# A chunked attention and expert block: state's delta behind the values, second layer's units reordered

## The edit

- The values of chunk n are computed directly behind the keys and projections, in C and DB in place of C and B.
- The delta comes behind them, in B in place of DB, and now waits for the projection in B to have been read. ScalarE copies the values over the old ones only once the delta has been computed.
- The transposed normed rows go to a quarter of FB in place of DB, and no longer wait for the delta to be added.
- The second layer's units come in the order 1, 2, 0 in place of 2, 1, 0, in EB, C and B in place of C, EB and DB; only unit 2 waits for the value copy.
- VectorE takes the norm ahead of adding the delta. The first two steps of the key diagonal stand ahead of the norm, its last step behind the delta.
- ScalarE takes the transposed rows between the two halves of the values.

```diff
@@ -195,11 +195,11 @@
         G_PARTS = 2
         LAG = 1
         FIRST_BANKS = [(C, FB, B)] * (NCH - 2) + [(C, DB, B), (bank[0], bank[1], EB)]
-        SECOND_BANKS = [(DB, EB, C)] * (NCH - 2) + [(C, DB, B), (bank[0], DB, B)]
-        ORDER, ORDER2 = (2, 0, 1), (2, 1, 0)
+        SECOND_BANKS = [(B, EB, C)] * (NCH - 2) + [(C, DB, B), (bank[0], DB, B)]
+        ORDER, ORDER2 = (2, 0, 1), [(1, 2, 0)] * (NCH - 2) + [(2, 1, 0)] * 2
         KEY_BANK = [bank[0]] + [A] * (NCH - 1)
-        VALUE_BANKS = [(EB, bank[1])] + [(C, B)] * (NCH - 1)
-        X1_BANK = [DB] * (NCH - 1) + [A]
+        VALUE_BANKS = [(EB, bank[1])] + [(C, DB)] * (NCH - 1)
+        X1_TURNED = [FB[:, 3 * P:4 * P]] * (NCH - 1) + [A[:, 0:P]]
         TURN_Y_BANKS = [(A, EB)] * (NCH - 1) + [(A, bank[0])]
 
         def first_count(c, u):
@@ -208,7 +208,7 @@
 
         def second_count(c, u):
 
-            return NU * c + ORDER2.index(u) + 1
+            return NU * c + ORDER2[c].index(u) + 1
 
         def unit_chunk(U):
 
@@ -428,12 +428,12 @@
                         pe.wait_ge(at_ready, 2 * (k + 1) + 2)
                     for h in (14, 15):
                         for half in HALVES:
-                            nc.tensor.matmul(DB[half, (h - 14) * DE:(h - 14) * DE + VW], kf[:, h, half], v1[:, h, :],
+                            nc.tensor.matmul(B[half, (h - 14) * DE:(h - 14) * DE + VW], kf[:, h, half], v1[:, h, :],
                                              start=(h == 14), stop=True, skip_group_check=True)
                     for g in range(4):
                         for j in range(4):
                             h, c = 4 * g + j, REST0 + g * DE
-                            mm = nc.tensor.matmul(DB[32 * j:32 * j + 32, c:c + VW], kf[:, h, P:KFW], v1[:, h, :],
+                            mm = nc.tensor.matmul(B[32 * j:32 * j + 32, c:c + VW], kf[:, h, P:KFW], v1[:, h, :],
                                                   start=False, stop=True, skip_group_check=True)
                     mm.then_inc(dl_done, 1)
 
@@ -463,9 +463,9 @@
                 def turn_x1(k):
 
                     pe.wait_ge(x1_ready, k + 1)
-                    if k < LAST:
-                        pe.wait_ge(dl_ready, k + 1)
-                    nc.tensor.transpose(X1_BANK[k][:, 0:P], x1_all[:, k], ident).then_inc(x1t_done, 1)
+                    if k == 0:
+                        pe.wait_ge(qk_ready, 8)
+                    nc.tensor.transpose(X1_TURNED[k], x1_all[:, k], ident).then_inc(x1t_done, 1)
 
                 def route(k):
 
@@ -559,18 +559,17 @@
                         if unit_chunk(U) == k and U != 4:
                             pe.wait_ge(at_ready, 2 * n + 1)
                             project_unit(U, FB if U == 6 else B)
+                    values(n, 0)
+                    values(n, 1)
+                    pe.wait_ge(qk_ready, min(k + 8, 4 * NGRP + 1) if k else 7)
                     grow_delta(k)
-                    values(n, 0)
-                    pe.wait_ge(qk_ready, min(k + 8, 4 * NGRP + 1) if k else 7)
-                    values(n, 1)
                     if k:
                         bias2(c)
                     turn_x1(k)
                     if k:
+                        second(c, 1)
                         pe.wait_ge(v_ready, 2 * n + 1)
                         second(c, 2)
-                        second(c, 1)
-                        pe.wait_ge(x1t_ready, k + 1)
                         pe.wait_ge(dl_ready, k + 1)
                         second(c, 0)
                 pe.wait_ge(steady_ready, 1)
@@ -682,6 +681,8 @@
                 def take_values(n, u):
 
                     act.wait_ge(v_done, 2 * n + u + 1)
+                    if n:
+                        act.wait_ge(dl_done, n)
                     nc.scalar.activation(v1[:, 8 * u:8 * u + 8, 0:DV], VALUE_BANKS[n][u][:].rearrange("p (h e) -> p h e", e=DV),
                                          ACT.Copy).then_inc(v_ready, 1)
 
@@ -700,7 +701,7 @@
                 def take_turned_x1(k):
 
                     act.wait_ge(x1t_done, k + 1)
-                    nc.scalar.activation(x1T[:, k % 2], X1_BANK[k][:, 0:P], ACT.Copy).then_inc(x1t_ready, 1)
+                    nc.scalar.activation(x1T[:, k % 2], X1_TURNED[k], ACT.Copy).then_inc(x1t_ready, 1)
                     if k:
                         act.wait_ge(l1_done, NU * k)
                     act.wait_ge(x1t_ready, k + 1)
@@ -811,8 +812,8 @@
                     take_values(n, 0)
                     if k == 0:
                         take_unit(6, FB)
+                    take_turned_x1(k)
                     take_values(n, 1)
-                    take_turned_x1(k)
                     if k:
                         second_products(c)
                     if n < LAST:
@@ -899,7 +900,7 @@
                                                    in1=mask.unsqueeze(1).broadcast_to([P, 8, P]),
                                                    op0=ALU.add, op1=ALU.mult).then_inc(at_ready, 1)
 
-                def key_diagonal(n):
+                def key_differences(n):
 
                     kb = KEY_BANK[n][:, 0:NH * DK].rearrange("p (h i) -> p h i", i=DK)
                     dve.wait_ge(k2_ready, n + 1)
@@ -910,6 +911,10 @@
                     step(nc.vector.scalar_tensor_tensor(out=kdiag[:], in0=kb, scalar=2.0,
                                                         in1=ksum[:].unsqueeze(2).broadcast_to([P, NH, DK]),
                                                         op0=ALU.mult, op1=ALU.subtract))
+
+                def key_squares(n):
+
+                    kb = KEY_BANK[n][:, 0:NH * DK].rearrange("p (h i) -> p h i", i=DK)
                     if n:
                         dve.wait_ge(dl_done, n)
                     nc.vector.tensor_tensor(kf[:, :, 0:DK], kdiag[:], kb, ALU.mult).then_inc(kd_ready, 1)
@@ -917,9 +922,9 @@
                 def add_delta(k):
 
                     dve.wait_ge(dl_done, k + 1)
-                    nc.vector.tensor_tensor(st[:, 14:16, 0:DE], DB[:, 0:2 * DE].rearrange("p (h e) -> p h e", e=DE),
+                    nc.vector.tensor_tensor(st[:, 14:16, 0:DE], B[:, 0:2 * DE].rearrange("p (h e) -> p h e", e=DE),
                                             st[:, 14:16, 0:DE], ALU.add)
-                    rest = DB[:, REST0:REST0 + NG * DE].rearrange("p (g e) -> p g e", e=DE)
+                    rest = B[:, REST0:REST0 + NG * DE].rearrange("p (g e) -> p g e", e=DE)
                     for e in range(2):
                         last = nc.vector.scalar_tensor_tensor(out=sx[:, :, e, :], in0=rest, scalar=block[e], in1=sx[:, :, e, :],
                                                               op0=ALU.mult, op1=ALU.add)
@@ -1008,6 +1013,8 @@
                 def add_bias2(c):
 
                     dve.wait_ge(b2_done, c + 1)
+                    if c < LAST - 1:
+                        dve.wait_ge(x1t_ready, c + 2)
                     if c and c < LAST:
                         dve.wait_ge(y_ready, c)
                     prod = prod2 if c < LAST else prod1
@@ -1062,7 +1069,8 @@
                         take_query_unit(0, 5, slice(P, GRP))
                     normalize(k, 0)
                     if k == 0:
-                        key_diagonal(0)
+                        key_differences(0)
+                        key_squares(0)
                     if k:
                         choose(c)
                     if c >= 1:
@@ -1089,12 +1097,12 @@
                     if k:
                         hidden_low(c)
                     add_residual(k)
-                    if k == 0:
-                        key_diagonal(n)
+                    if n < LAST:
+                        key_differences(n)
+                    norm(k)
                     add_delta(k)
-                    norm(k)
-                    if k and n < LAST:
-                        key_diagonal(n)
+                    if n < LAST:
+                        key_squares(n)
                     if k:
                         add_bias2(c)
                     if k:
@@ -1283,11 +1291,11 @@
 
                 def second_weights(u):
 
-                    if u == ORDER2[0]:
+                    if u == ORDER2[0][0]:
                         pool.wait_ge(in_w2, 16)
                     cols = slice(u * EU * D, (u + 1) * EU * D)
                     nc.gpsimd.tensor_copy(w2_hi[:, cols], w2_raw[:, cols]).then_inc(w2_hi_ready, 1)
-                    pool.wait_ge(w2_hi_ready, ORDER2.index(u) + 1)
+                    pool.wait_ge(w2_hi_ready, ORDER2[0].index(u) + 1)
                     nc.gpsimd.tensor_tensor(w2_lo[:, cols], w2_raw[:, cols], w2_hi[:, cols], ALU.subtract).then_inc(w2_lo_ready, 1)
 
                 nc.gpsimd.memset(k2[:, :, DK:2 * NA:NA], 1.0).then_inc(init_g, 1)
@@ -1311,7 +1319,7 @@
                     if k == 0:
                         for u in ORDER:
                             first_weights(u)
-                        for u in ORDER2:
+                        for u in ORDER2[0]:
```

## The program it belongs to

```python
qf, kf = taylor_exp(q), taylor_exp(k)          # 1, x, x*x of 16 features
A = jnp.tril(jnp.einsum('bhnf,bhmf->bhnm', qf, kf))
y = jnp.einsum('bhnm,bhme->bhne', A, v)
z = 1.0 / (jnp.einsum('bhlf,bhlf->bhl', qf, jnp.cumsum(kf, axis=2)) + EPS)
out = (y * z[..., None]).transpose(0, 2, 1, 3).reshape(b, l, -1) @ Wo
x = _layernorm(x + out)
h = gelu(_mixture(x, C1, W1))                  # C: softmax of the top 3 of 12
x = _layernorm(x + _mixture(h, C2, W2) + C3 @ b2)
```

## Baseline

| | |
|---|---|
| time, median of 3 runs | 371.42 us (371.18 to 371.46) |
| profiled execution: its own time | 370.78 us |
| profiled execution: its span | 369.0 us |
| TensorE matmul busy | 351.3 us (95%) |
| VectorE busy | 262.7 us (71%) |
| ScalarE busy | 258.6 us (70%) |
| GpSimd busy | 187.2 us (51%) |
| mean granted TensorE clock | 0.993 |
| chain that ended last | 84% TensorE, 9% VectorE, 2% issue |

### Profiler output for the unedited kernel

The page is one execution under the profiler, slowest core; times in us unless marked ns, Lnnn a source line. Parts: engine busy times, 40 slices in busy tenths (PEclk is TensorE's granted clock), DMA queues, the critical chain, the costliest instruction groups (busy, mean ns, idle before and its releaser), DMA issues.

```text
span 369.0 us, 13670 instructions
## 1 busy us (share of the span) xinstructions
PE 351.3 (95%) x5695; PEld 277.3 (75%) x5695; DVE 262.7 (71%) x680; ACT 258.6 (70%) x513; POOL 187.2 (51%) x284
## 2 busy tenths in 40 slices
PE   7889999999999999999999999999999999999892
PEld 5575778788777877878787787878778787877651
DVE  3534587777768777776877678687767868675885
ACT  3674777778777776887778687667768767776371
POOL 4798354764726346572643737265473726511133
PEclk9999999999999999999999999999999999999997
DMA  7910000000000000000000000000000000000000
GB/s 259 286 48 2 3 3 4 9 2 2 12 2 9 3 11 3 2 9 4 9 3 12 2 2 9 4 9 3 11 2 2 9 4 9 2 9 4 0 4 21
DMA packets 5533, 7.37 MB, mean 20 GB/s; under 512 B 672, under 2 KB 4320, under 8 KB 5472
## 3 DMA queue, kind: packets, MB, share of 16 engines
q1 hardware_dynamic: 5328, 6.41, 5.5%
q10 hardware_dynamic: 144, 0.09, 0.1%
HBM read 5.45 MB, written 1.05 MB: 18 GB/s over the span
## 4 chain that ended last, share of the span: by engine, by line
PE 84%; DVE 9%; issue 2%; POOL 1%; DMA 1%; ACT 1%; SPq 0%; POOLq 0%; DVEq 0%
PE ef L394 9%; PE abcd L348 8%; PE ef L397 8%; PE s L420 7%; PE abcd L350 6%; PE abcd L349 6%; PE ef L459 5%; PE ef L406 5%; DVE hsum L991 3%; PE ef L348 3%; DVE at L897 3%; PE abcd L436 2%; PE abcd L308 2%; PE abcd L339 2%; PE abcd L449 2%
## 5 line engine op out<-in xcount | busy, mean ns | idle before, releaser
L1219 POOL TENSOR_TENSOR kf<-k 128x1088 f32<-128x1088 f32 x30 | 66.6, 2246 | 2.8 <-ACT k L769 2.3
L394 PE MATMUL ef<-st,qf 128*64 128x66 f32 x960 | 59.0, 224 | 1.4 <-issue 0.2
L397 PE MATMUL ef<-v,at 128*64 128x66 f32 x1024 | 60.3, 222 | 0.0
L394 PEld LDWEIGHTS ef<-st,qf 128*64 128x64 f32 x960 | 51.8, 137 | 3.9 <-issue 2.8
L397 PEld LDWEIGHTS ef<-v,at 128*64 128x64 f32 x1024 | 53.8, 137 | 0.9 <-issue 0.8
L667 ACT ACTIVATE qf<-abcd,cst 128x1024 f32<-128x1024 f32 x30 | 31.8, 1111 | 19.4 <-PE abcd L308 17.9
L718 ACT ACT_TABLE_LOAD x32 | 41.1, 1283 | 1.7 <-PEq L1372 1.2
L973 DVE TENSOR_TENSOR prod<-ef,mix_all 128x512 f32<-128x512 f32 x28 | 19.4, 692 | 31.4 <-PE ef L350 31.4
L897 DVE SCALAR_TENSOR_TENSOR at<-abcd,cst 128x1024 f32<-128x1024 f32 x32 | 37.5, 1215 | 5.1 <-ACT abcd L680 5.1
L680 ACT ACTIVATE abcd<-abcd,cst 128x1024 f32<-128x1024 f32 x32 | 33.5, 1086 | 10.6 <-PE abcd L339 8.4
L420 PEld LDWEIGHTS s<-v,kf 128*64 128x64 f32 x840 | 28.1, 137 | 9.7 <-issue 7.8
(11 more groups left out here) (211 smaller groups left out, 890.2 us busy)
## 6 DMA issues: line engine op xcount, KB each, us to landing
out<-x_all SPq DMA_DIRECT2D x16, 64.0 KB, 2.2
xT_all<-xT SPq DMA_DIRECT2D x1, 960.0 KB, 7.1
w_raw<-w1T SPq DMA_DIRECT2D x1, 768.0 KB, 4.3
w_raw<-w2T SPq DMA_DIRECT2D x1, 768.0 KB, 9.8
w_raw<-wkv SPq DMA_DIRECT2D x1, 640.0 KB, 4.9
wo_sb<-wo SPq DMA_DIRECT2D x1, 512.0 KB, 8.4
wqk_sb<-wqk SPq DMA_DIRECT2D x1, 256.0 KB, 2.9
cst<-consts SPq DMA_DIRECT2D x1, 128.0 KB, 2.6
```

What stands on the lines that cost most here:

```text
L394: nc.tensor.matmul(ef[half, p, c:c + VW], qf[k % 2][:, h, half], st[:, h, :], start=first, stop=False, skip_group_check=True)
L397: mm = nc.tensor.matmul(ef[half, p, c:c + VW], at[:, h, half], v1[:, h, :], start=first and not k, stop=True, skip_group_check=True)
L1219: nc.gpsimd.tensor_tensor(out4, here, ahead, ALU.mult).then_inc(kp_ready, 1)
```

## A guess before measuring

The prediction took TensorE, busy 95% of the span, to bound the kernel. About 0.2 us gained per chunk in 14 chunks made 2.8 us, giving 368.8 us, range 367.2 to 371.7.

## Timing with the edit

New time over old: 0.9932, so faster.

The changed kernel takes 369.01 us (median of 5 runs, 368.09 to 369.5), the kernel before 371.42 us (371.18 to 371.52). The ratio of the means is 0.9932, 95% interval 0.9913 to 0.995: faster by 0.7%.

What follows compares the result with a forecast made beforehand.

Steps and rivals of the forecast that it cites:

- the two mechanisms it named: Per chunk on TensorE: one change between plain f32 and split products saved, about 0.1 us; attention's VectorE multiply ready earlier.
- VectorE's new chain: From the mask's end at 288.56: values 1.5 us, delta 1.12, adding 1.0, squares 0.33, bias 0.3, multiply 0.69, ending at 293.5.
- TensorE's own arrival: TensorE reaches the next attention at about 293.95, after the 293.7 at which VectorE's multiply would let it start.
- the saved change between products: With keys, values, delta, bias in that order, one change between plain f32 and split products drops out, about 0.1 us per chunk.
- The norm's earlier place gains little: VectorE's norm ahead of adding the delta: little gain, since it was ready at 291.08, before the bias was through.
- Counting nothing for GpSimd and ScalarE: Value copy waits for delta, key products start 1.1 us later; idle times of 1.4 us (ScalarE), 2.7 us (GpSimd) stand behind.
- the way to slower that the prediction named as strongest: Delta ends 1.5 us later; VectorE's chain or GpSimd-delayed exponentials 0.2 us past TensorE's arrival give about 374 us; slower 0.13.

## Review

### Why the prediction was right, and where not

The forecast was 368.8 us (367.2 to 371.7), the time is 369.01 us. The direction and the size hold, and the two mechanisms it named are there; but that the time came out within 0.2 us is luck. The ends of chunks 1 to 14 gained 3.8 us where 2.8 were forecast, and the first chunk lost what the forecast did not see: 0.7 us for a new wait and, in the profiled execution, 1.6 us with TensorE's clock at its lower level.

**The main cause: the gate of the next attention.** At the end of a chunk TensorE first waits for VectorE to mask the scores and then runs from one product to the next, except that the next attention had to wait for a VectorE multiply that reads the bank it will write. The second layer's unit 1, which this multiply takes, was computed second and is now first. From the route (the product with the routing weights) to the attention it is 0.24 us in place of 0.41. With that order of the units alone, on the kernel before, the time was 369.57 us against 371.43 (ratio of the means 0.9942, 0.9926 to 0.9959), and the stretch that holds the ends of chunks 1 to 14 was 2.4 us shorter, of the 3.8 us that the whole change takes out of it. The prediction added up VectorE's new chain from rows of the kernel before and put the multiply's end 4.9 us after the mask's release; 4.92 were measured (287.68 to 292.60), with the values 0.09 us longer than assumed and the last two steps 0.1 us shorter in sum. TensorE's own arrival was put at 5.39 us and measured at 5.40, but without the terms of that sum, and in this chunk the saved change between products that it counts on did not take place; so the last hundredths are chance.

**The order of the products on TensorE: right in size, wrong in place, and in part in kind.** The prediction said that one change between plain f32 and split products falls away in each chunk, for 0.1 us. The gain is 0.17 us, but only in the nine chunks with a projection (2.88 to 2.71 us from the projection to the bias). In the other five TensorE waits for the mask at this point, and the bias comes 2.57 us after the release in place of 2.58. As to kind, one product of 128x64 more between two 128x128 products gave 374.21 us, one of 128x128 and the same type 370.66 us, and 367.8 us were measured without either: the shape of the tile costs 0.25 us a chunk, a change there and back. The Trainium skill, TensorEngine Tiling (Array Packing), Key Properties, says that changing the tiling mode drains TensorE. These two runs agree in that the change of shape costs time. But the second split product behind the plain one was late by about 0.1 us with either shape, so of the 0.17 us only the half that comes ahead of the plain products is put down to shape by these runs; for the other half it stays open. 14 x 0.17 and 9 x 0.17 are 3.9 us; 3.8 were measured, where the sum of the prediction had 2.8.

**The first chunk: the step that was missing.** The prediction noted that ScalarE's copy of the values now waits for the delta, counted nothing for it because of the idle time behind it in later chunks, and multiplied a gain by 14 without a term for chunk 0. There the diff puts a wait of its own: the normed rows go to FB, FB holds a projection until ScalarE has copied it, and this copy stands behind that of the values. TensorE's route came 0.69 us later for it. With the projection copied first, and nothing else changed, the time was 367.8 us (367.6 to 368.0), and 0.4 of the 0.69 us came back; TensorE then waited 1.37 us for the squares of the keys, and 0.3 us stayed. Another 1.56 us in the profiled execution is TensorE's clock at its lower level just after. Its cause stays open: it fell after an idle time of 1.36 us, but of four kernels with one and the same program up to that point and 1.36 to 1.37 us of idle time, three kept the upper level in their profiles and one did not.

**"The norm's earlier place gains little": true of the kernel before, wrong for the new one.** In the kernel before the norm was ready at 291.08 us, 0.4 us before TensorE took it, so by these rows moving it alone gains nothing. But the swap puts the delta's end 1.6 us later, and the norm would have gone with it: with the old order on VectorE put back, the changed kernel took 387.8 us (ratio 1.0429), with 1.2 us of waiting a chunk. It is a condition of the change, worth more than the whole gain.

**Counting nothing for GpSimd and ScalarE was right from chunk 1 on, but only just.** GpSimd's key products start 1.1 us later in 13 chunks. ScalarE's 17.9 us of idle time ahead of the query squares are gone: in one chunk the exponential now starts at 296.37 and ends at 296.60, while the squares start at 296.53, so the two follow each other without a gap, and these still come 0.78 us after the first feature product, as before. So the way to slower that the prediction named as strongest, a delayed exponential, was near, and in that chunk it had next to no time left to spare.

### What to carry to other kernels

When TensorE is the limit, look at who reads the bank that the next stage will write, and compute first what that reader needs: one swap of units gave 2.4 of the 3.8 us gained. Keep products of the same tile shape together, but count a saved change only where TensorE isn't waiting anyway. And cost the first chunk by itself: it can hold a wait that no other chunk has.

### What the runs showed of the hardware

A change of tile shape on TensorE, 128x128 to 128x64 and back, cost 0.24 to 0.25 us more than the same product with a 128x128 tile. With nothing but a plain f32 product of the same tile shape in between, that product's start was not delayed (0.23 us, as between split products), yet the second split product after it came 0.08 to 0.09 us late (0.32 us behind the first).

TensorE's clock fell to 1.2 GHz for some 3 us in the first chunk's end in three of eight profiles. It did so after idle times of 1.36 and 0.37 us (the changed kernel), of 1.93 and 0.37 us (with the norm behind the delta), and of 1.36 us (with the bias between the values); each stretch cost about 1.6 us. With 1.36 to 1.37 us of idle time and the same program up to there, three other profiles kept the upper level, and so did the two with 0.34 to 0.35 and 0.47 us. What decides between these is not shown.
